# Softmax scaling of the slot logits moved from ScalarE to VectorE in an eight-core attention and FFN kernel

**Trace summary.** One profiled execution on the slowest core, in us unless ns is written; L12 is line 12 of the kernel. 1 busy time (PEld: TensorE's weight loads), 2 busy tenths in 40 slices (PEclk: granted clock), 3 DMA queues, 4 the chain that ended last, 5 costly groups with the idle time before them and its releaser, 6 DMA issues.

```text
span 198.5 us, 3464 instructions; the slowest of 8 cores (197.0 to 198.5 us)
## 1 busy us (share of the span) xinstructions
PE 192.6 (97%) x1340; PEld 160.9 (81%) x1340; DVE 113.4 (57%) x239; ACT 114.6 (58%) x197; POOL 44.6 (22%) x54
## 2 busy tenths in 40 slices
PE   8899999989999999999999999999999999999995
PEld 8899879878898878778789789998988986575563
DVE  0035368688959548938465394996796690000243
ACT  2021546388385664757634969757287967859300
POOL 1011101241325200323235000000000590954000
PEclk9999999999999999999999999999999999999999
DMA  5999999998000000200050000000000000000001
GB/s 156 263 310 314 352 324 344 343 339 301 26 0 0 3 0 0 58 0 0 0 213 2 3 2 0 0 3 0 0 0 3 0 0 3 0 2 0 0 3 53
DMA packets 4770, 16.97 MB, mean 86 GB/s; under 512 B 529, under 2 KB 785, under 8 KB 4370
## 3 DMA queue, kind: packets, MB, share of 16 engines
q1 hardware_dynamic: 4754, 16.75, 25.8%
HBM read 16.49 MB, written 0.26 MB: 84 GB/s over the span
## 4 chain that ended last, share of the span: by engine, by line
PE 84%; DVE 6%; DMA 3%; ACT 3%; issue 2%; POOL 1%; SPq 0%; DVEq 0%; ACTq 0%
PE psum L290 13%; PE psum L1003 12%; PE psum L292 12%; PE psum L291 12%; PE psum L1135 4%; PE psum L1177 4%; PE psum L885 4%; PE psum L1061 4%; PE psum L1233 4%; DMA pack<-in_packed 3%; PE psum L906 2%; PE psum L897 2%; PE psum L973 2%; PE psum L1077 2%; DVE l_s L799 1%
## 5 line engine op out<-in xcount | busy, mean ns | idle before, releaser
L1003 PE MATMUL psum<-w12r 128*128 128x256 f32 x128 | 30.1, 381 | 0.0
L1003 PEld LDWEIGHTS psum<-w12r 128*128 128x128 f32 x128 | 23.4, 190 | 2.8
L290 PE MATMUL psum<-e_lo,xn_hi 128*128 128x256 f32 x64 | 18.4, 287 | 0.0
L291 PE MATMUL psum<-e_hi,xn_lo 128*128 128x256 f32 x64 | 18.1, 283 | 0.0
L292 PE MATMUL psum<-e_hi,xn_hi 128*128 128x256 f32 x64 | 18.1, 283 | 0.0
L448 POOL TENSOR_TENSOR part_sum<-part_sum,l_s 128x1024 f32<-128x1024 f32 x6 | 14.3, 2390 | 10.5 <-ACT l_s L595 9.9
L838 DVE RECIPROCAL rec<-psum 128x512 f32<-128x512 f32 x1 | 3.4, 3357 | 23.2 <-PE psum L1209 23.2
L564 ACT ACTIVATE w12r<-w12r,w_neg 128x255 f32<-128x255 f32 x32 | 14.0, 502 | 3.4 <-DMA w12r<-in_fw 3.4
L414 POOL TENSOR_TENSOR small<-small 128x2 f32<-128x2 f32 x16 | 11.5, 720 | 18.6 <-DVE small L654 17.5
L290 PE MATMUL psum<-xTD_lo,se_hi 128*128 128x256 f32 (+1 forms) x44 | 15.3, 348 | 0.0
L639 DVE BATCH_NORM_STATS2 small<-xs 128x6 f32<-128x256 f32 x32 | 12.0, 415 | 5.4 <-DMA xs<-in_x 5.0
(11 more groups left out here) (182 smaller groups left out, 477.2 us busy)
## 6 DMA issues: line engine op xcount, KB each, us to landing
w12r<-in_fw SPq DMA_DIRECT2D x16, 512.0 KB, 17.2
xs<-in_x SPq DMA_DIRECT2D x4, 256.0 KB, 11.9
slot_s<-in_slot SPq DMA_DIRECT2D x1, 1024.0 KB, 19.6
se_f<-in_slotT SPq DMA_DIRECT2D x1, 1024.0 KB, 21.5
w_f<-in_w SPq DMA_DIRECT2D x1, 1024.0 KB, 6.6
wo0s<-in_wo SPq DMA_DIRECT2D x1, 640.0 KB, 15.2
wk0s<-in_wk SPq DMA_DIRECT2D x1, 512.0 KB, 4.4
wq0s<-in_wq0T SPq DMA_DIRECT2D x1, 512.0 KB, 7.8
```

Of the source, the lines that this page charges most:

```text
L290: nc.tensor.matmul(outp, lhs[0], rhs[1], start=start, stop=False, skip_group_check=True)
L291: nc.tensor.matmul(outp, lhs[1], rhs[0], start=False, stop=False, skip_group_check=True)
L1003: last = mm(bank[5][:, m * D:(m + 1) * D], w12r[g % WBUFS][:, w1c + m * P:w1c + (m + 1) * P], w12r[g % WBUFS][:, w2c:w2c + D], start=c == ...
```

**Old kernel.**

| What | Value |
|---|---|
| time, median of 3 (lowest to highest) | 200.66 us (200.46 to 200.71) |
| the profiled execution: time, span of its slowest core | 200.62 us, 198.5 us |
| spans of the 8 cores | 197.0 to 198.5 us |
| PE, PEld, DVE, ACT, POOL busy | 192.6, 160.9, 113.4, 114.6, 44.6 us |
| granted TensorE clock | 0.999 to 1.000 on every core |
| chain that ended last, by engine | PE 84%, DVE 6%, DMA 3%, ACT 3%, issue 2%, POOL 1% |

**Computes.**

```python
xn = rms_norm(x, gamma_x)
se = rms_norm(slot_embeds, gamma_slot)
logits = jnp.einsum('bsd,etd->bset', xn, se)
dispatch = jax.nn.softmax(logits, axis=1)          # over the tokens s
slots = jnp.einsum('bsd,bset->betd', xn, dispatch)
h = jax.nn.gelu(slots @ w1, approximate=False)
processed = h @ w2
combine = jax.nn.softmax(logits.reshape(b, s, e * t), axis=-1)
out = jnp.einsum('bnd,bsn->bsd', processed.reshape(b, e * t, d), combine)
```

**Modification.** ScalarE's function `scale`, a copy in place of `ef` with the reciprocal as its scale, goes. VectorE's function `scale` gets a multiplication in place of `ef` by the reciprocal, a [128, 1] operand read per partition, behind a wait on the reciprocal. The semaphores keep their names and counts, and the list is the same.

```diff
@@ -564,10 +564,6 @@
-            def scale(m):
-                act.wait_ge(l_rec, m + 1)
-                a_.activation(ef[m % 3][:, :], ef[m % 3][:, :], ACT.Copy, scale=sc["rcol"][:, m:m + 1]).then_inc(l_norm, 1)
-
             def weights_T(m):
                 act.wait_ge(t_psum, m + 1)
                 if m >= 4:
@@ -609,7 +605,7 @@
-                     "se_out": se, "query_out": query, "sig_out": sig_, "val_out": val, "normed_out": normed, "L_out": logits, "fold": fold, "scale": scale,
+                     "se_out": se, "query_out": query, "sig_out": sig_, "val_out": val, "normed_out": normed, "L_out": logits, "fold": fold,
@@ -803,6 +799,8 @@
             def scale(m):
                 dve.wait_ge(l_exp, m + 1)
                 v_.reciprocal(sc["rcol"][:, m:m + 1], sc["zcol"][:, m:m + 1]).then_inc(l_rec, 1)
+                dve.wait_ge(l_rec, m + 1)
+                v_.tensor_scalar(ef[m % 3][:, :], ef[m % 3][:, :], sc["rcol"][:, m:m + 1], None, ALU.mult).then_inc(l_norm, 1)
```

**Outcome.** Slower: a run takes 1.4% more time than it did.

With the change the kernel takes 203.14 us (median of 9) against 200.71 us (median of 10 of the kernel before); the ratio is 1.0135, with a 95% interval from 1.0103 to 1.0166. It is slower by about 2.7 us by the ratio, between 2.1 and 3.3 us, and by 2.4 us between the medians. One of the nine executions, of 211.54 us with one core at a mean granted clock of 0.959, counts in the median and not in the ratio.

What follows compares the result with a forecast made beforehand. The prediction took TensorE as the bound, busy 29.98 of 30.00 us from 116 to 146 us. It summed 200.7 + 4.1 - 0.4 to about 204.4 us and predicted 204.2 us, range 200.9 to 205.4 us.

Steps and rivals of the forecast that it cites:

- a push of one multiplication at that place: End of the stage: the last multiplication pushes two `top` steps and the last two `e_lo`, with TensorE's transposes right behind.
- ScalarE's freed 9 us: ScalarE loses eight copies of 1146 ns, 9.0 us, but almost nothing waits for it; TensorE directly gains 0.38 us.
- `e_lo` of tile 2 late by some 3 us: VectorE's list at 1.2 us a multiplication: this step is late, and TensorE's logits of tile 6 wait for their PSUM pair.
- TensorE late by 4.1 us: At the transposes of the maximum: VectorE and TensorE both late by about 4.1 us, nearly all of which stays.
- smaller slips: Deduction of 0.4 us from the sum, for smaller slips or waits absorbed.
- seven multiplications: VectorE, 116 to 146 us: those from tile 1 on put about 8 us into some 6.4 us free.
- the length of the multiplication: VectorE's new 128x1024 multiplication: 1.2 us or 0.65 us, the first taken as likelier, 60 to 40.
- The short case: Multiplication at 0.65 us: the walk leaves only the last push, 0.6 to 0.7 us, giving 201.3 us.
- the last push: End of VectorE's list before the transposes at 149.05 us: 0.6 to 0.7 us late if a multiplication takes 0.65 us.
- The gain: First transposes: ScalarE's relief gives TensorE directly its wait of 0.38 us before them.

**Why the kernel was slower, and where the forecast was off.**

The main cause: VectorE works through its list in order, and with the change three of the eight multiplications, those of tiles 3, 4 and 7, stood ahead of steps that TensorE's next work hung on. In another order of the same list the same eight cost nothing: with the scaling of tiles 3 and 4 behind the logits of tile 5, and the running maximum of tile 6 ahead of the scaling of tile 7, the stretch from the first scaled logits to the transposes of the maximum took 43.6 to 43.7 us, as before the change, against 46.1 us with it.

**How a late VectorE reached TensorE.** Each multiplication starts what stands behind it about 0.8 us later: the step behind a reciprocal began 0.08 us after the reciprocal's start before (144.04 - 143.96) and 0.87 us after it with the change (146.63 - 145.76). The first row is of the kernel before (the maximum behind it started at 144.04), the other three are with the change.

```profile
143.96 0.16 DVE L805 RECIPROCAL small<-small 128x1 f32<-128x1 f32 x1 [1.31 <-ACT ef L554]
...
145.76 0.16 DVE L801 RECIPROCAL small<-small 128x1 f32<-128x1 f32 x1 [1.31 <-ACT ef L554]
145.96 0.76 DVE L803 TENSOR_SCALAR ef<-ef,small 128x1024 f32<-128x1024 f32 x1
146.63 2.55 DVE L810 TENSOR_TENSOR top<-top,l_s 128x1024 f32<-128x1024 f32 x2
```

The multiplications of tiles 2, 3 and 4 stood ahead of the logits of tile 5; these rows are the scaled logits of tile 5 and `e_lo` of tile 2, before and then with the change.

```profile
120.26 1.27 DVE L799 TENSOR_SCALAR_CACHE_REDUCE l_s<-psum,small 128x1024 f32<-128x1024 f32 x1
124.37 1.22 DVE L629 TENSOR_TENSOR e_lo<-psum,e_hi 128x1024 fp32r<-128x1024 f32 x1 [2.65 <-ACT e_hi L460]
...
122.98 1.28 DVE L795 TENSOR_SCALAR_CACHE_REDUCE l_s<-psum,small 128x1024 f32<-128x1024 f32 x1
126.67 1.23 DVE L625 TENSOR_TENSOR e_lo<-psum,e_hi 128x1024 fp32r<-128x1024 f32 x1 [2.22 <-ACT e_hi L460]
```

Counted from the first scaled logits (105.37 before, 105.47 with the change), the logits of tile 5 came out of PSUM 2.6 us later (17.5 against 14.9 us), of which 2.2 us came from these three and 0.4 us was left over from the multiplication of tile 1 (the reciprocal of tile 2 started at 11.0 instead of 10.6 us). The exponential behind them started 2.2 us later, since before the change ScalarE had been busy with its copies when they were ready, and `e_lo` of tile 2 started 2.2 us later as well. The logits of tile 6 need the PSUM banks that this `e_lo` reads: TensorE had 0.7 us of room and started them 1.5 us late. With the scaling of tiles 3 and 4 moved behind the logits of tile 5, that wait was gone and 1.7 us of the 2.45 came back.

**How the end of the stage paid again.** The multiplication of tile 7 stood ahead of two maximum steps and the last two `e_lo`, which run without a gap, and TensorE's transposes of the maximum start right behind the last. With only this one multiplication given back to ScalarE the stretch shrank by 0.8 us, to 45.3 or 45.4 us. With the maximum of tile 6 moved ahead of it, into 1.31 us in which VectorE had been idle, the same 0.8 us came back with the multiplication kept; the same move in the kernel before gained nothing (43.7 to 43.8 us). The forecast had this step right: a push of one multiplication at that place goes straight to TensorE.

**The direction was right for the reason given.** The forecast said that TensorE bounds the stage, that ScalarE's freed 9 us buy almost nothing, that VectorE's list cannot take the work where it falls, and named the logits of tile 6 and the transposes of the maximum as the places. The waits are there, 1.02 and 0.95 us. Two sizes were too large: it had `e_lo` of tile 2 late by some 3 us, measured 2.2 us, and TensorE late by 4.1 us, less 0.4 us for smaller slips, at the transposes of the maximum, measured 2.4 us. It forecast 204.2 us, 3.5 us more; the measured loss is 2.4 us between the medians and 2.7 us by the ratio. Its text has a sum of 204.4 us beside the 204.2 us that it predicts, a slip of 0.2 us. It also set seven multiplications against the 6.4 us that VectorE had free from 116 to 146 us; only six fall there, as that of tile 1 starts at 109.85 us. And ScalarE's relief bought more than the forecast gave it, once VectorE was late: with ScalarE's copies kept beside the same multiplications on VectorE, VectorE waited 1.04 us for ScalarE and the stretch was 1.1 us longer than with the change.

**The term that was mis-sized is the length of the multiplication.** The forecast drew it from two forms at 256 columns, 408 ns with two per-partition operands and 260 ns with a constant, and took 1.2 us for 1024 columns as likelier than 0.65 us. Measured: 754 ns. The form with two per-partition operands was no guide for one with a single such operand. That form also does two operations, a subtraction and a multiplication, and no run tells whether the second operand or the second operation makes it longer. The rate of 1.04 ns a column does not follow from the gap that the forecast names, since 148 ns for 128 columns is 1.16 ns; it does follow from VectorE's two-input rows, 1220 ns for the 1024 columns of `e_lo` and 687 ns for the 512 of `xTD_lo`. The Trainium skill, page "VectorE: DVE Perf Modes", section on the perf-mode tier table, lists `tensor_scalar` on fp32 in SBUF at two elements a cycle; this case's trace agrees for the single operand, since 754 ns for 1024 columns is far under the 1220 ns of the two-input maximum of the same size, and disagrees for the form with two, whose 408 ns for 256 columns are as long as the 410 ns of a two-input operation of that size:

```profile
L727 DVE TENSOR_TENSOR probs<-psum,small 128x256 f32<-128x256 f32 x4 | 1.6, 410 | 0.0
```

**The short case was sized wrong too, so the nearness of the forecast is partly luck.** For a multiplication of 0.65 us the forecast left only the last push and said 201.3 us. The measured 0.754 us is much nearer to that length than to 1.2 us, yet the wait at the logits of tile 6 was there, and more than half of the loss with it. As an estimate from the rows, a multiplication 0.1 us shorter would have taken some 0.4 us off the 2.2 us by which `e_lo` of tile 2 was late (four multiplications stand ahead of it), and with 0.7 us of room TensorE would still have stood about 1.1 us late there. A part of each step that the length leaves out is the wait for the reciprocal just ahead: the multiplication starts 0.20 us after the reciprocal's start (145.96 - 145.76), where an independent step starts after 0.08 us. The text of the forecast does not show where else its walk for the short case lost the rest. So a length that was too long and a short case that was too cheap in part made up for each other; what a multiplication of 1.2 us would have cost, no run shows.

**The gain was right and was taken back at once.** The first transposes started 0.53 us earlier, without their wait of 0.38 us. Then TensorE waited 0.63 us at the logits of tile 5 for `e_lo` of tile 0, since, by the timeline, the multiplication of tile 1 holds up the logits of tile 2 and with them the exponential in front of that `e_lo`. The forecast did not see this wait; net, TensorE was 0.07 us late there.

**What is not the cause.** It is not the handover from VectorE to TensorE: with ScalarE's copies kept and a multiplication of the same length on VectorE that nothing waits for, TensorE reached the logits of tile 6 as late as with the change (22.5 us after the first scaled logits, 21.0 us before), and the stretch took 47.2 to 47.3 us. It is not the sum of VectorE's work, since all eight multiplications stayed on VectorE in the reordered kernel that took 43.6 to 43.7 us. The granted TensorE clock was 0.999 to 1.000 on every core of the profiled executions before and after. Not tried was the reordering without the push of tile 1, so the 0.6 us at the logits of tile 5 are explained from the timeline alone.

**What to carry to other kernels.**

When work moves to an in-order engine, ask for each place what stands behind it in that engine's list and how much room the waiting engine has there; the engine's free time in total says little. Here one multiplication of eight cost a third of the loss, moving two from ahead of one logits tile to behind it took back the rest, and reordering two spots took back all of it. A move that keeps the list is two changes at once, engine and priority, so forecast the list as well. Take the length of a new instruction from the same form, with as many per-partition operands and as many operations.

**What the runs showed of the hardware.**

- A VectorE multiplication of 128x1024 fp32 in SBUF by one per-partition operand takes 754 ns, in place or into another tile alike, and the next step starts 0.67 us after its start (146.63 - 145.96). The form with two per-partition operands and two operations takes 408 ns for 256 columns, more than half as long for a quarter of the columns.
- ScalarE's scaled copy of the same tile took 1146 ns, so VectorE is the faster engine for it; the move lost all the same.
- A reciprocal of 128x1 takes 0.16 us, but a step that needs it starts 0.20 us after its start and an independent one 0.08 us after.
